# x of the third chunk loaded ahead of its A, and VectorE's and ScalarE's orders around B's halves and the ternary pieces

## Chip, cores and metric

The kernel runs on one core of a Trainium2 chip. The metric is the device time of one execution in microseconds (us); lower is better. Engines by their short names: PE is TensorE (matmul), DVE is VectorE, ACT is ScalarE, POOL is GpSimd, SP is SyncE, which here only issues DMAs. ACT issues DMAs too, between its own instructions.

## What is computed

x has 128 x 32 rows of 512. Each batch row picks one of 16 LoRA experts by `itok`. A gated FFN with a LoRA term in each of its three products is followed by a ternary-weight FFN on quantized activations, and x is added at the end:

```python
gate = x @ Wg.T + 0.5 * (x @ A_gate[e].T) @ B_gate[e].T      # up alike
act  = silu(gate) * up
y    = act @ Wd.T + 0.5 * (act @ A_down[e].T) @ B_down[e].T
# second FFN: weights rounded to -1, 0, 1 (times their mean), inputs to 8 bits per row
g, u = bitlinear(y, w_gate), bitlinear(y, w_up)
out  = x + bitlinear(square(relu(g)) * u, w_down)
```

## The kernel before

The 4096 rows are worked in 16 chunks of 256; chunks are counted as in the code, i = 0 to 15, so that the third is i = 2. Each chunk has eight batch rows and so eight experts. A float32 operand is split into two f16 halves, hi (made by ACT) and lo (made by DVE), and each product is three matmuls.

**A chunk of the first FFN.** `lora_a(i)` multiplies x by A. DVE turns the result into masked rows (`t_gu_rows`), PE transposes them (`turn_t_gu`, line 658) and DVE copies them back (`tst_gu_copy`). Then the gate and up products run in six "pairs" of 128-column tiles, each ending with matmuls against B (`lora_tile`, line 677). After a pair ACT does `silu`, DVE `act_pair`, POOL the lo half. Then come `down` of the first 128 rows, `lora_a_down`, `lora_a(i + 1)`, `down` of the other 128 rows, `turn_t_gu(i + 1)`, `down_lora` and, in chunks 0 to 2, the dense part of the next chunk's first pair. After that DVE scales the result (`d_scale`) and ACT rounds it (`y_round`), which sets the `ps_o` banks free for the third pair of the next chunk.

**What a chunk needs.** SP loads x (`load_x`), gathers A (`gather_a_gu`) and B (`gather_b`), and spreads B's halves into `b_gu` (`spread_b_gu`: two DMAs from `b_hi`, one from `b_lo`), in the order in which `body` on SP lists them; each step that must wait holds all those behind it. x and A of a chunk share one buffer, `x_stage`, except that A of chunks 0 and 1 goes to `a_gu_first`. Where A goes to `x_stage`, x of the next chunk is loaded only when both halves of A have been made (`held((s_agu_lo, i + 2))`, line 565). `split_x` on DVE makes x's halves. `a_gu_hi`, `a_d_hi`, `b_hi_next` on ACT and `a_gu_lo`, `a_d_lo`, `b_lo_part` on DVE make those of A, of A of the down product, and of B.

**The ternary weights.** They must be ready for the second FFN, whose first rows run in chunk 3 (`fresh=True`). They come in 20 pieces, 14 of gate and up and 6 of down, loaded by ACT's queue into 12 slots. In chunks 1 and 2 ACT sums their magnitudes (`abs_sum`). With the scales known (`weight_scales` in chunk 2, after the second pair) DVE scales and rounds each piece (`ternary_round`, line 1404) and ACT takes its sign (`ternary`, line 1073); a sign also issues the load that takes over the slot. `THIRD` is the order of the pieces; the last six in it are those of down. `ROUND_THIRD[n]` are the pieces done after pair n of chunk 2, and `ROUND_LATER` those after its last pair.

**Order.** Every engine runs its instructions in the order written, and the orders of chunks 0 to 3 are written out by hand: `first_body`, `second_body`, `third_body` and `body(3, fresh=True)` on ACT (from line 1085) and DVE (from line 1411). Chunks 4 to 14 are a loop, chunk 15 and a tail end the program.

Of the kernel before, what the change touches and what calls it, by code (L numbers as in the profile page):

```python
# [24 lines left out]
def adaln_ffn(nc, xc, x, itok, wgT, wuT, wdT, a_gu_all, a_d_all, b_all,  # L25
# [44 lines left out]
    B_ALL = B_GU + H  # L70
# [7 lines left out]
    with ExitStack() as ctx:  # L78
# [348 lines left out]
        ABS_FIRST, ABS_AHEAD = 4, 8  # L427
        ABS_SECOND = [(), (0, 1), (2, 3), (4, 5), (6, 7), (8, 9)]
        ABS_LATER, ABS_THIRD = range(10, 18), range(18, NP)
        ROUND_THIRD = [THIRD[0:0], THIRD[0:4], THIRD[4:6], THIRD[6:8], THIRD[8:8], THIRD[8:8]]  # L430
        ROUND_LATER = [THIRD[8:13], THIRD[13:NP]]

        DOWN_BESIDE = [2, 4, 5]
        assert len(ROUND_THIRD) == PAIRS
# [4 lines left out]
        def _(sp):  # L439
# [8 lines left out]
            def held(wait):  # L448
                sp.wait_ge(*wait)
                sp.sem_inc(s_passed, 1)  # L450
# [75 lines left out]
            expert = later  # L526
# [15 lines left out]
            def body(i, kept=None, fresh=False):  # L542

                if kept == 0:
                    expert = experts(i + 1)
                    held((s_xlo, i + 1))
                    gather_a_gu(expert, a_gu_in)
                held((s_o, TILES * i))
                spread_b_d((1,), b_lo)
                held((s_q, TILES * i))  # L550
                if kept is None and not fresh:
                    held((s_f, FSTEPS * (i - 1 - KEPT)))
                turn_q(qT if kept is None else qT_kept[kept])
                if kept != 0:
                    expert = experts(i + 1)
                held((s_blo, i + 2))
                gather_b(expert)
                if kept != 0:
                    held((s_xlo, i + 1))
                    gather_a_gu(expert, a_gu_in)  # L560
                if kept is None:
                    if not fresh:
                        held((s_out, 16 * TILES * (i - 1 - KEPT)))
                    load_xres(i - 1, xres, s_xres)
                held((s_agu_lo, i + 2))
                load_x(i + 1)
                held((s_gu, PAIRS * (i + 1)))
                held((s_bhi, i + 3))
                spread_b_gu(HI_LANES, b_hi)
                held((s_blo, i + 3))  # L570
                spread_b_gu(LO_LANES, b_lo)
                held((s_ad_lo, i + 1))
                if kept is None:
                    for s in range(TILES):
                        held((s_qh, TILES * (i - 1 - KEPT) + s + 1))
                        turn_qh(s)
                    store_y(i - 1, 0)
                    held((s_e, TILES * (i - KEPT)))
                gather_a_d(expert)
                if kept is None:  # L580
                    store_y(i - 1, 1)
# [387 lines left out]
        def _(act):  # L969
# [25 lines left out]
            def a_gu_hi(i):  # L995
                act.wait_ge(s_agu, 16 * CB * (i + 1))
                if not isinstance(i, int) or i > 0:
                    act.wait_ge(s_a, TILES * i)
                src = a_gu_first if isinstance(i, int) and i < 2 else x_stage[:, :, :].rearrange("p k n -> p (k n)")
                nc.scalar.activation(a_gu[:, 0].rearrange("p b k r -> p (b k r)"), src,  # L1000
                                     ACT.Copy, scale=W_SCALE).then_inc(s_agu_hi, 1)

# [29 lines left out]
            def abs_sum(n):  # L1032
                act.wait_ge(s_stage[slot_of(1, n)], 16 * arrivals(1, n))
                w = piece_view(1, n)

                to = w
                if n in LEFT:
                    act.wait_ge(s_agu_lo, 2)
                    act.wait_ge(s_abs, SECOND.index(n))
                    to = a_gu_first[0:w.shape[0], 0:w.shape[1]]  # L1040
                nc.scalar.activation(to, w, ACT.Abs, accum_out=wsum[0:w.shape[0], n:n + 1]).then_inc(s_abs, 1)
# [56 lines left out]
            def second_body():  # L1098
                y_round(0, 0)
                y_round(0, 1)  # L1100
                spread_b_d_hi(1)
                for at in range(ABS_FIRST, ABS_AHEAD):
                    load_piece(1, SECOND[at])
                for _, n, bank in LONE_STEPS:
                    abs_next(ABS_SECOND[n])
                    silu(1, n, bank)
                    if n == 2:
                        a_d_hi(1)
                        a_gu_hi(2)
                b_hi_next(2)  # L1110
                abs_next(ABS_LATER)

            def third_body():
                y_round(1, 0)
                y_round(1, 1)
                spread_b_d_hi(2)
                abs_next(ABS_THIRD)
                load_piece(2, THIRD[len(LEFT)])
                for _, n, bank in LONE_STEPS:
                    silu(2, n, bank)  # L1120
                    if n == 2:
                        a_d_hi(2)
                    if n == 4:
                        a_gu_hi(3)
                    for m in ROUND_THIRD[n]:
                        ternary(m)
                for m in ROUND_LATER[0]:
                    ternary(m)
                b_hi_next(3)
                for m in ROUND_LATER[1]:  # L1130
                    ternary(m)

            def body(i, fresh=False, last=False):
                y_round(i - 1, 0)
                y_round(i - 1, 1)
                spread_b_d_hi(i)
                done = i - 1 - KEPT
                for kind, n, bank in STEPS:
                    if kind == "p":
                        silu(i, n, bank)  # L1140
                        if n == 2:
                            a_d_hi(i)
                        if n == 4 and not last:
                            a_gu_hi(i + 1)
                    else:
                        relu_gate(FSTEPS * done + n, n, n % 2, bank, fresh=fresh and n < 2)
                        if n == 1 and not last:
                            b_hi_next(i + 1)
                        if n == NBLK:
                            h_round(TILES * done, hbuf[:, 0], 0)  # L1150
                h_round(TILES * done + 1, hbuf[:, 1], 1)
# [80 lines left out]
        def _(dve):  # L1232
# [9 lines left out]

            def a_gu_lo(i):
                dve.wait_ge(s_agu_hi, i + 1)
                src = a_gu_first if isinstance(i, int) and i < 2 else x_stage[:, :, :].rearrange("p k n -> p (k n)")
                lo_half(a_gu[:, 1].rearrange("p b k r -> p (b k r)"), src, W_SCALE,
                        a_gu[:, 0].rearrange("p b k r -> p (b k r)")).then_inc(s_agu_lo, 1)

# [162 lines left out]
            def first_body():  # L1411
                for _, n, bank in FIRST_STEPS:
                    act_pair(0, n, bank)
                    if n in DOWN_BESIDE:
                        weight_lo(NGU + DOWN_BESIDE.index(n))
                for m in range(NGU + len(DOWN_BESIDE), NP):
                    weight_lo(m)
                a_d_lo(0)
                split_x(1)
                a_gu_lo(1)  # L1420
                t_d_lanes(0, ps_t)
                b_lo_part(3, 0, B_ALL)
                t_gu_rows(1, 0)
                t_gu_rows(1, 1)
                tst_gu_copy(1)

            def second_body():
                d_scale(0, 0)
                d_scale(0, 1)
                q_store(0, 0)  # L1430
                q_store(0, 1)
                for _, n, bank in LONE_STEPS:
                    act_pair(1, n, bank)
                    if n == 2:
                        a_d_lo(1)
                        a_gu_lo(2)
                split_x(2)
                t_d_lanes(1)
                t_gu_rows(2, 0)
                t_gu_rows(2, 1)  # L1440
                b_lo_part(4, 0, B_ALL)
                tst_gu_copy(2)

            def third_body():
# [4 lines left out]
                for _, n, bank in LONE_STEPS:  # L1449
# [4 lines left out]
                        weight_scales()  # L1454
                    if n == 2:
                        a_d_lo(2)
                    if n == 4:
                        a_gu_lo(3)
                    for m in ROUND_THIRD[n]:
                        ternary_round(m)  # L1460
                split_x(3)
                for m in ROUND_LATER[0]:
                    ternary_round(m)
                t_d_lanes(2)
                t_gu_rows(3, 0)
                t_gu_rows(3, 1)
                b_lo_part(5, 0, B_ALL)
                tst_gu_copy(3)
                for m in ROUND_LATER[1]:
                    ternary_round(m)  # L1470

            def body(i, fresh=False, last=False):
# [7 lines left out]
                for kind, n, bank in STEPS:  # L1480
                    if kind == "p":
# [2 lines left out]
                            a_d_lo(i)  # L1484
                        if n == 4 and not last:
                            a_gu_lo(i + 1)
                    else:
                        h_block(FSTEPS * done + n, n, n % 2, bank, hbuf)
                        if n == 1 and not last:
# [206 lines left out]
```

## Time and profile before

| | |
|---|---|
| three runs | 1053.41, 1049.12, 1052.09 us; median 1052.09 |
| the profiled execution | 1050.69 us, its span 1048.8 us |
| mean granted TensorE clock | 0.995 of 2.4 GHz |
| busy share of the span: PE, DVE, ACT, POOL | 97%, 58%, 35%, 14% |
| chain that ended last, share by engine | PE 83%, DVE 4%, SP's queue 4%, DMA 3%, ACT 3% |
| DMA | 150.81 MB, mean 144 GB/s |

All times in the rows are us from the start of the span, in the profiled execution. A busy share says how much of the span an engine worked, not whether it was waited for. For that one reads what PE waited for, where in the span, and then the instructions of the releasing engines just ahead. The first 200 us, chunks 0 to 3, are the part in which the engines' orders differ from chunk to chunk.

### The profile page before, as it was taken

To read this page: it belongs to the slowest core of one execution; us is meant where nothing else is said; L and a number is where in the kernel's file an instruction comes from. 1 tells how busy PE (TensorE), PEld (TensorE's weight loads), DVE (VectorE), ACT (ScalarE), POOL (GpSimd) and SP (SyncE) were. 2 spreads that over 40 slices of the span, in tenths; PEclk is the share of its full clock that TensorE was granted. 3 is DMA by queue.
4 is the path that set the end of the run, shared out by engine and by line. 5 is a ranking of instruction groups with operands and counts; after the bars stand their busy time and mean duration, and the time that the engine had idled before them with its cause. 6 is when DMAs were issued, how large, how long until landed. Compare 5 with 4: busy or idle time off the path is not lost.

```text
span 1048.8 us, 25491 instructions
## 1 busy us (share of the span) xinstructions
PE 1021.8 (97%) x9899; PEld 711.7 (68%) x9899; DVE 608.4 (58%) x1356; ACT 367.1 (35%) x486; POOL 141.8 (14%) x104
## 2 busy tenths in 40 slices
PE   8799897999999999999999999999999999999997
PEld 7567674757668586775857668586675857768443
DVE  7663556583754827466383754837466383753586
ACT  5515544532414314141332414315142331412274
POOL 1402010111101011010111101011010111101050
PEclk9999999999999999999999999999999999999999
DMA  9969866644543463444545434463344445430233
GB/s 302 333 216 280 236 190 213 152 132 134 150 96 104 128 176 114 97 139 120 138 128 136 145 94 106 128 174 116 94 136 124 140 128 132 147 94 26 70 79 101
DMA packets 139405, 150.81 MB, mean 144 GB/s; under 512 B 72641, under 2 KB 112322, under 8 KB 137442
## 3 DMA queue, kind: packets, MB, share of 16 engines
q1 hardware_dynamic: 126482, 126.27, 44.3%
q10 hardware_dynamic: 12880, 23.96, 6.9%
q8 instruction: 29, 0.48, 0.2%
q14 instruction: 14, 0.11, 0.0%
HBM read 86.31 MB, written 8.39 MB: 90 GB/s over the span
## 4 chain that ended last, share of the span: by engine, by line
PE 83%; DVE 4%; SPq 4%; DMA 3%; ACT 3%; issue 2%; POOL 1%; ACTq 0%; POOLq 0%; DVEq 0%
PE ps_o L633 10%; PE ps_o L634 10%; PE ps_o L635 10%; PE ps_u L871 6%; PE ps_g L633 4%; PE ps_u L634 4%; PE ps_g L634 4%; PE ps_u L633 4%; PE ps_g L635 4%; PE ps_u L635 4%; PE ps_g L716 4%; PE ps_u L718 4%; DMA x_stage<-in_xc 1%; SPq L461 1%; PE ps_g L854 1%
## 5 line engine op out<-in xcount | busy, mean ns | idle before, releaser
L1623 POOL TENSOR_TENSOR act_area<-gact,act_area 128x512 f16<-128x512 f32 x96 | 122.4, 1275 | 846.3 <-DVE act_area L1347 846.3
L1344 DVE SCALAR_TENSOR_TENSOR gact<-ps_u,gact 128x512 f32<-128x512 f32 x64 | 43.8, 685 | 182.0 <-ACT gact L1054 182.0
L633 PE MATMUL ps_g<-x_hi,wg_hi 128*128 128x256 f16 x504 | 138.0, 274 | 0.5 <-DVE gact L1344 0.5
L633 PE MATMUL ps_o<-wd_both,act_area 128*128 128x512 f16 (+1 forms) x352 | 134.6, 382 | 3.9 <-DVE wd_both L1240 2.6
L634 PE MATMUL ps_g<-x_lo,wg_hi 128*128 128x256 f16 x504 | 137.9, 274 | 0.0
L635 PE MATMUL ps_g<-x_hi,wg_lo 128*128 128x256 f16 x504 | 137.9, 274 | 0.0
L633 PE MATMUL ps_u<-x_hi,wu_hi 128*128 128x256 f16 x504 | 137.4, 273 | 0.0
L635 PE MATMUL ps_u<-x_hi,wu_lo 128*128 128x256 f16 x504 | 137.4, 273 | 0.0
L634 PE MATMUL ps_u<-x_lo,wu_hi 128*128 128x256 f16 x504 | 137.4, 273 | 0.0
L635 PE MATMUL ps_o<-wd_both,act_area 128*128 128x512 f16 (+1 forms) x352 | 134.4, 382 | 0.0
L634 PE MATMUL ps_o<-wd_both,act_area 128*128 128x512 f16 (+1 forms) x352 | 134.3, 382 | 0.0
L1054 ACT ACTIVATE gact<-ps_g 128x512 f32<-128x512 f32 x64 | 37.7, 592 | 245.0 <-PE ps_u L681 239.1
L1045 ACT ACTIVATE rbuf<-ps_o,small 128x512 f32<-128x512 f32 x32 | 24.8, 776 | 159.6 <-DVE small L1330 159.6
L716 PE MATMUL ps_g<-w_area,qT 128*128 128x512 bf16 (+1 forms) x224 | 80.3, 361 | 0.0
L718 PE MATMUL ps_u<-w_area,qT 128*128 128x512 bf16 (+1 forms) x224 | 80.3, 361 | 0.0
L1240 DVE SCALAR_TENSOR_TENSOR b_lo<-b_raw,b_hi 128x3264 f16<-128x3264 f32 (+2 forms) x17 | 57.1, 3357 | 27.2 <-ACT b_hi L1021 26.9
L871 PE MATMUL ps_u<-w_area,qhT_area 128*128 128x512 bf16 (+1 forms) x297 | 66.6, 379 | 1.4 <-ACT qhT_area L1219 1.4
L633 PEld LDWEIGHTS ps_o<-wd_both,act_area 128*128 128x128 f16 (+1 forms) x352 | 34.6, 98 | 45.7 <-issue 4.6
L1070 ACT ACTIVATE stage<-stage,small 128x1376 f32<-128x1376 f32 x26 | 40.0, 1537 | 69.5 <-DVE small L1370 69.5
L635 PEld LDWEIGHTS ps_o<-wd_both,act_area 128*128 128x128 f16 (+1 forms) x352 | 34.5, 98 | 42.3 <-issue 1.1
L634 PEld LDWEIGHTS ps_o<-wd_both,act_area 128*128 128x128 f16 (+1 forms) x352 | 34.7, 99 | 38.5 <-issue 0.8
L633 PEld LDWEIGHTS ps_g<-x_hi,wg_hi 128*128 128x128 f16 x504 | 49.5, 98 | 10.9 <-issue 1.2
(243 smaller groups left out, 2115.9 us busy)
## 6 DMA issues: line engine op xcount, KB each, us to landing
b_raw<-in_b_all SPq DMA_DIRECT2D x120, 204.0 KB, 3.8
b_gu<-b_hi SPq DMA_DIRECT2D x30, 688.0 KB, 5.7
qhT_area<-in_a_d_all SPq DMA_DIRECT2D x128, 88.0 KB, 2.1
b_gu<-b_lo SPq DMA_DIRECT2D x15, 688.0 KB, 8.0
x_stage<-in_xc SPq DMA_DIRECT2D x15, 512.0 KB, 3.5
x_stage<-in_a_gu_all SPq DMA_DIRECT2D x112, 64.0 KB, 2.7
xres<-in_x SPq DMA_DIRECT2D x28, 256.0 KB, 2.8
out<-xres SPq DMA_DIRECT2D x28, 256.0 KB, 2.6
```

The source lines that it names most:

```text
L633: pe.matmul(psum_out, l_hi, r_hi, start=first, stop=False)
L634: pe.matmul(psum_out, l_hi, r_lo, start=False, stop=False)
L635: return pe.matmul(psum_out, l_lo, r_hi, start=False, stop=last)
L716: pe.matmul(gate[:, 0:c1 - c0], turned[:, s, k, :], w3g[:, k, c0:c1], start=(k == 0), stop=(k == KH - 1))
L718: mm = pe.matmul(up[:, 0:c1 - c0], turned[:, s, k, :], w3u[:, k, c0:c1], start=(k == 0), stop=(k == KH - 1))
L871: mm = pe.matmul(to[:, :], turned[0:K, k, :], w3d[0:K, k, :], start=(k == 0), stop=(k == KF - 1))
L1045: nc.scalar.activation(yq[:, s], ps_o[s][:, :], ACT.Identity, bias=magic[:, :], scale=dscale[:, s:s + 1]).then_inc(s_yr, 1)
L1054: nc.scalar.activation(gact[0:M, p % 2, 0:n].rearrange("p a n -> p (a n)"), banks[bank][0][0:M, 0:n * CH], ACT.Silu, scale=gate_unscale).t ...
L1070: nc.scalar.activation(h, h, ACT.Identity, bias=magic[:, :], scale=hscale[:, c:c + 1]).then_inc(s_hr, 1)
L1240: return v.scalar_tensor_tensor(out=dst, in0=src, scalar=scale, in1=hi, op0=ALU.mult, op1=ALU.subtract)
L1344: v.scalar_tensor_tensor(out=a, in0=banks[bank][1][0:M, 0:n * CH], scalar=gate_unscale * ACT_SCALE, in1=a, op0=ALU.mult, op1=ALU.mult).the ...
L1623: nc.gpsimd.tensor_tensor(act_lo[0:M, 2 * p:2 * p + n].rearrange("p a n -> p (a n)"), gact[0:M, p % 2, 0:n].rearrange("p a n -> p (a n)"), ...
```

## The change

x of chunk 2 is loaded ahead of chunk 2's A, which goes to `a_gu_first` as those of chunks 0 and 1 do. A of chunks 2 and 3 is split after the fourth pair instead of the third and the fifth. In chunk 2 six ternary pieces instead of eight are made between the pairs, eight after them, and the six of down move into chunk 3, two after each of its first three pairs. B's lo half moves ahead of other DVE work in chunks 0 and 2, B's hi half of chunk 3 ahead of the later pieces on ACT.

```diff
-        ROUND_THIRD = [THIRD[0:0], THIRD[0:4], THIRD[4:6], THIRD[6:8], THIRD[8:8], THIRD[8:8]]
-        ROUND_LATER = [THIRD[8:13], THIRD[13:NP]]
+        ROUND_THIRD = [THIRD[0:0], THIRD[0:3], THIRD[3:3], THIRD[3:5], THIRD[5:6], THIRD[6:6]]
+        ROUND_LATER = [THIRD[6:NGU], THIRD[NGU:NP]]
@@ SP, body: chunk 1 (kept == 0)
                     held((s_xlo, i + 1))
-                    gather_a_gu(expert, a_gu_in)
+                    load_x(i + 1)
+                    held((s_agu_lo, i + 1))
+                    gather_a_gu(expert, a_gu_first)
@@ SP, body, further down
-                held((s_agu_lo, i + 2))
-                load_x(i + 1)
+                if kept != 0:
+                    held((s_agu_lo, i + 2))
+                    load_x(i + 1)
@@ ACT a_gu_hi, DVE a_gu_lo
-                src = a_gu_first if isinstance(i, int) and i < 2 else x_stage...
+                src = a_gu_first if isinstance(i, int) and i < 3 else x_stage...
@@ ACT abs_sum, for the pieces that write to a_gu_first
-                    act.wait_ge(s_agu_lo, 2)
+                    act.wait_ge(s_agu_lo, 3)
@@ ACT and DVE, second_body
                     if n == 2:
                         a_d_hi(1)
+                    if n == 3:
                         a_gu_hi(2)
@@ ACT and DVE, third_body
-                    if n == 4:
+                    if n == 3:
                         a_gu_hi(3)
@@ ACT, end of third_body
+                b_hi_next(3)
                 for m in ROUND_LATER[0]:
-                    ternary(m)
-                b_hi_next(3)
-                for m in ROUND_LATER[1]:
                     ternary(m)
@@ ACT body and DVE body, after a pair n (DVE: ternary_round)
+                        if fresh:
+                            for m in ROUND_LATER[1][2 * n:2 * n + 2]:
+                                ternary(m)
@@ DVE, end of first_body
+                b_lo_part(3, 0, B_ALL)
                 t_d_lanes(0, ps_t)
-                b_lo_part(3, 0, B_ALL)
@@ DVE, end of third_body
                 split_x(3)
-                for m in ROUND_LATER[0]:
+                b_lo_part(5, 0, B_ALL)
+                for m in ROUND_LATER[0][0:4]:
                     ternary_round(m)
                 t_d_lanes(2)
                 t_gu_rows(3, 0)
                 t_gu_rows(3, 1)
-                b_lo_part(5, 0, B_ALL)
+                for m in ROUND_LATER[0][4:5]:
+                    ternary_round(m)
                 tst_gu_copy(3)
-                for m in ROUND_LATER[1]:
+                for m in ROUND_LATER[0][5:]:
                     ternary_round(m)
```

## Rows read from the trace of the kernel before

**Rows 1.** What PE waited for, 0 to 260 us: total, times, longest.

```profile
PE ps_g L681 <- DMA b_gu<-b_lo: 6.3, 2, 4.0
PE ps_x L651 <- DVE x_lo L1240: 4.1, 2, 3.2
PE ps_o L633 <- DVE wd_both L1240: 2.6, 1, 2.6
PE ps_o L633 <- ACT rbuf L1045: 1.3, 2, 1.1
PE ps_o L633 <- POOL act_area L1623: 1.2, 1, 1.2
```

**Rows 2.** PE's timeline: start, duration, instruction, idle before and releaser.

```profile
109.92 0.32 PE L651 MATMUL ps_x<-a_gu,x_hi 128*64 128x128 f16 x2 [3.21 <-DVE x_lo L1240]
...
171.01 0.28 PE L662 MATMUL ps_x<-id,gact 128*128 128x128 f16 x2
```

**Rows 3.** PE by stretch: length, busy (instructions), granted clock, DMA share, GB/s.

```profile
32.70:36.10 3.40, 2.91 (x61) 1.00 0.98 363
48.20:51.50 3.30, 3.30 (x10) 0.50 1.05 274
109.60:113.00 3.40, 3.08 (x36) 0.50 1.02 400
...
181.30:184.60 3.30, 3.30 (x28) 0.50 1.08 379
190.40:1015.00 824.60, 824.06 (x7930) 1.00 0.45 122
```

**Rows 4.** Chain of waits that ended last, 95 to 200 us: start, duration.

```profile
95.53 12.27 DMA x_stage<-in_xc
...
180.50 6.03 DMA stage<-in_fdT
```

**Rows 5.** SP's timeline, and the landing of line 455's DMAs from 137 us.

```profile
71.56 0.53 SPq L466 DMA_DIRECT2D b_gu<-b_lo  x1
...
79.86 4.69 SPq L455 DMA_DIRECT2D x_stage<-in_a_gu_all  x8
...
137.22 5.17 SPq L455 DMA_DIRECT2D x_stage<-in_a_gu_all  x8
...
DMA to landing us min/median/max: 3.3/4.3/4.9
```

**Rows 6.** DVE's timeline, 60 to 200 us.

```profile
64.55 0.23 DVE L1296 COPY gact<-ps_t 128x64 f32<-128x64 f32 x1 [6.64 <-PE ps_t L854]
...
109.69 0.22 DVE L1296 COPY gact<-ps_g 128x64 f32<-128x64 f32 x1
...
113.11 0.29 DVE L1274 COPY gact<-ps_x 128x128 f32<-128x128 f32 x1
...
115.24 3.55 DVE L1240 SCALAR_TENSOR_TENSOR b_lo<-b_raw,b_hi 128x3264 f16<-128x3264 f32 x1
...
134.17 1.18 DVE L1408 TENSOR_SCALAR w_area<-w_area,small 128x1024 f32<-128x1024 f32 x1
135.27 2.07 DVE L1408 TENSOR_SCALAR stage<-stage,small 128x1024 f32<-128x1024 f32 x3
...
156.02 1.22 DVE L1240 SCALAR_TENSOR_TENSOR a_gu<-x_stage,a_gu 128x1024 f16<-128x1024 f32 x1
```

**Rows 7.** ACT's timeline, 60 to 200 us.

```profile
146.88 1.15 ACT L1030 ACTIVATE w_area<-stage,small 128x1024 bf16<-128x1024 f32 x1 [3.33 <-DVE stage L1408]
...
149.63 0.60 ACT L1054 ACTIVATE gact<-ps_g 128x512 f32<-128x512 f32 x1 [0.47 <-ACT w_area L1030]
151.84 0.72 ACT L1030 ACTIVATE w_area<-w_area,small 128x512 bf16<-128x512 f32 x1 [1.61 <-DVE w_area L1408]
...
154.82 1.05 ACT L1000 ACTIVATE a_gu<-x_stage 128x1024 f16<-128x1024 f32 x1
...
169.37 2.91 ACT L1021 ACTIVATE b_hi<-b_raw 128x3264 f16<-128x3264 f32 x1
```

More of the change, by code:

```diff
@@ L998, in a_gu_hi @@
                     act.wait_ge(s_a, TILES * i)
-                src = a_gu_first if isinstance(i, int) and i < 2 else x_stage[:, :, :].rearrange("p k n -> p (k n)")
+                src = a_gu_first if isinstance(i, int) and i < 3 else x_stage[:, :, :].rearrange("p k n -> p (k n)")
                 nc.scalar.activation(a_gu[:, 0].rearrange("p b k r -> p (b k r)"), src,
@@ L1244, in a_gu_lo @@
                 dve.wait_ge(s_agu_hi, i + 1)
-                src = a_gu_first if isinstance(i, int) and i < 2 else x_stage[:, :, :].rearrange("p k n -> p (k n)")
+                src = a_gu_first if isinstance(i, int) and i < 3 else x_stage[:, :, :].rearrange("p k n -> p (k n)")
                 lo_half(a_gu[:, 1].rearrange("p b k r -> p (b k r)"), src, W_SCALE,
@@ L1435, in second_body @@
                         a_d_lo(1)
+                    if n == 3:
                         a_gu_lo(2)
@@ L1456, in third_body @@
                         a_d_lo(2)
-                    if n == 4:
+                    if n == 3:
                         a_gu_lo(3)
@@ L1486, in body @@
                             a_gu_lo(i + 1)
+                        if fresh:
+                            for m in ROUND_LATER[1][2 * n:2 * n + 2]:
+                                ternary_round(m)
                     else:
```

## Prediction

> **What bounds the kernel now.** Read the stretches of PE first, then what PE waited for, then the engines just ahead of each wait. From 190 us nearly to the end PE is busy 824.06 of 824.60 us at the full clock [rows 3]: the change does not touch that work, so it can win only ahead of it, and whatever PE wins there should go through to the end unchanged. Up to 190 us PE does wait [rows 1]. Five of those waits lie in the chunks that the change reorders: 3.2 us for x of chunk 2 (the longest of the two `ps_x` waits) and 0.9 for x of chunk 3 (the other: 4.1 less 3.2); 1.2 for the last lo halves that POOL makes in chunk 2; 4.0 for B's lo half of chunk 3; 1.1 for the rounding of chunk 2's result, with which DVE and ACT came late. That is 10.4 us. After the first and the fourth the granted clock stood at 0.50, which is 1.2 GHz, while PE worked 3.08 and 3.30 us [rows 3]; at 2.4 GHz this work takes half, so another 1.5 and 1.65 us. In all at most 13.55 us are to be had here. The waits before 60 us (2.6 and 2.3 us) are not touched.
>
> **Part 1: x of chunk 2.** The chain of waits shows its load taking 12.27 us from 95.53 on [rows 4]: it stands on SP's queue behind eight gathers of B. After the change it is issued in front of A, where before A's gather began at 79.86 [rows 5]. It even comes earlier, because of an edit that looks small: B's lo half of chunk 1 now precedes `t_d_lanes(0)` on DVE. DVE stood idle for 6.64 us before that step [rows 6], and the lo half takes 3.55, so it costs nothing there; if that idle time were gone, the 3.55 us would fall on `t_d_lanes(0)`, whose reader is PE. SP waits for this half (its spread left at 71.56 [rows 5]), and everything behind it on SP - the gather of A for the down product, x, A, the spread for the down product - moves ahead by up to 7 us; the transposes and B's gather behind them follow up to the point where SP waits for `q`. Even at the 12.27 us of before, x issued by 80 lands at 92, and DVE wants it after chunk 1's last pair, at about 100 (an estimate: PE is in the `down` that ends at 106.7). The `ps_x` wait of 3.2 us goes, and with it the 1.5 us at half clock: **4.7 us**. B of chunk 2 follows: its lo half started at 115.24, behind `t_d_lanes(1)` from 109.69 and `t_gu_rows(2)` from 113.11 [rows 6]. Now these start when PE has `lora_a_down` done, at 106.7, so the lo half starts at 106.7 + 3.42 + 2.13 = 112.3, that is 2.9 us earlier, while PE comes 4.7 us earlier. PE did not wait for it before, and I take no new wait (bounds 0 and 1.8).
>
> **Part 2: the order in chunk 2.** ACT and DVE now run A's halves of chunk 3 after the fourth pair. When does this A land? Its last gather left at 142.06 (137.22 + 5.17 less 0.33, one issue's length, an estimate from the eight in 5.17) and landed 3.3 to 4.9 us later, median 4.3 [rows 5]; SP now comes 2.9 us earlier, with B's lo half. I take 4.3 and get 143.4 (142.4 to 144.0). From there it is one chain, ACT and DVE in turn, each step in its written order:
> A's hi half 1.05 [rows 7] to 144.5; its lo half 1.22 [rows 6] to 145.7; the first rounded piece 0.69 (2.07 for three) to 146.4; two signs of 1.15, each with 0.47 for the load behind it [rows 7], to 149.6; then silu of pair 5, its product, a half-width piece rounded: 2.21 from the silu at 149.63 to the sign at 151.84 [rows 7], so 151.8; that sign 0.72 and its load 0.47 to 153.0; the last silu, half as wide, about 0.4 (estimate from 0.60), to 153.4. Now B's hi half of chunk 3, 2.91 [rows 7], to 156.3, and its lo half 3.55 to 159.9. Before, the two began at 169.37 and behind it. B's hi half thus starts at 153.4 instead of 169.37, 16 us earlier, while PE comes about 4 us earlier, so **the 4.0 us wait for it and the 1.65 at half clock go**, with some 8 us to spare.
> But the lo half stands now in front of `t_d_lanes(2)` and `t_gu_rows(3)`, and so do four pieces: one of 0.69 and three of half the width, about 1.9 together. From 159.9 this makes 161.8, then 3.42 and 2.13: 167.3. Queued behind it is `turn_t_gu(3)` on PE, and behind that `down_lora` and the next chunk. PE's turn came at 171.01 [rows 2]. Without the waits for x (4.7 and 0.9) and for POOL (1.2) PE would be there at 164.2. So **a new wait of about 3 us stands at the turn** (line 662), part of it perhaps still at POOL's last lo half, whose silu is in the same chain. Of the 6.8 us won up to here 171.01 - 167.3 = **3.7 us** are left.
>
> **Part 3: behind the turn.** In DVE's order the scaling of chunk 2's result no longer stands behind the six down pieces, one of which waited 6.03 us for its load [rows 4]. What is left ahead of it are four pieces, some 2.2 us, so it is done by 173, before PE has gone through a pair: **the 1.1 us wait goes**. The six pieces come back in chunk 3: five signs of 1.15, one of 0.72, two loads of 0.47, 7.4 us on ACT, and about 4.0 on DVE, in the time of three pairs. ACT works 35% of the span, so this fits, and I take 0; the bounds are 0 and 1.5 (below).
>
> **Sum.** 3.7 + 4.0 + 1.65 + 1.1 = 10.45 us, from 1050.69 to 1040.2. The median of the three runs stands 1.4 us above the profiled execution, inside their spread of 4.3, so I do not add it but let the upper end take it in.
>
> **The rivals.**
> *The clock falls at the turn.* After the wait of 2.3 us at 32.7 us (6.3 less 4.0) PE stayed at 1.00, after the one of 2.6 at 47.9 it was granted 0.50 [rows 1, 3]. My new wait lies in between or just above, if some of it stands at POOL's. Then 1.65 us come back: 1041.9.
> *The turn does not wait.* If A lands at its earliest and DVE gets to its rows before PE, all 13.55 us are won: 1037.1. The chain speaks against it: 2.13, 3.42 and 1.9 us stand on DVE behind B's lo half whenever A lands.
> *The pieces hold up chunk 3.* ACT's first relu there stands behind the sign of the last two pieces, and these behind a DVE step and loads that are issued only two pairs before. A rounding took 1.18 us beside a POOL subtraction and 0.69 alone [rows 6]; three pairs with 0.49 more each give 1.5 us, if none of it is covered: 1041.7. If a load is late by one landing of 6.03 us and the clock then falls for 1.65, 1047.9. Against it: the loads of all but two pieces are issued in chunk 2. On the 1.18 us, the Trainium skill, "SBUF — State Buffer", section "Who interferes with whom", says that such a VectorE operation and GpSimd share a pair of ports as an exclusive lock, so that the later one is blocked for the whole instruction; by that rule moving pieces beside POOL's subtractions costs up to 1.5 us, as in the sentence above, and the trace agrees with the 0.49.
> *The change does not do what it says.* If x of chunk 2 is still late, 4.7 us stay, though part of that the turn would have eaten: 1043.3 (3.1 us of it).
> *Slower.* ACT now stands waiting for A of chunk 3 one pair earlier, with silu of the last two pairs and all of B behind it. From 143.4 on each us that A lands later moves the turn by one. It decides at 10.45 us later, less 1.65 for the clock: 13 us from issue to landing. The slowest row, x behind the same B, had 12.27 [rows 4]. At 16 us it would be 1040.2 + 11.7 + 1.65 = 1053.6.
>
> **How the numbers follow.** Forecast 1040.2: 0.40. Clock fall at the turn: 0.25. No wait at the turn: 0.10. Chunk 3 held up: 0.14 (0.09 of it near 1041.7). x still late: 0.05. Slower: 0.06, two thirds of it past the bound. The range from 1036.0 to 1045.5 takes in the first, second and third case with the bounds of A's landing, the small form of the fourth and the fifth, and leaves out about 0.15. A measurement of this kernel can tell about 0.5%, 5.3 us, from no change, which is 1046.8 against the median. Below lies all but the late load in chunk 3 and the slower case: faster 0.88, within 0.08, slower 0.04.
>
> **What would show it.** Right: no `ps_x` wait at line 651 and no `ps_g` wait for `b_gu` after 40 us, x of chunk 2 issued near 72 to 80, a new wait of some 3 us at line 662 near 164 to 167 released by DVE, none by `rbuf` at 190. The part on the clock: one stretch at 0.50 after that turn, or none. Wrong: a wait of PE for `gact` in chunk 3, or a wait at line 662 that is nowhere. What would break the sum is a chain of ACT and DVE in chunk 2 that is longer than its steps, for instance a piece that has not landed when DVE comes to it.

## The result, and the profile after

| | before | after |
|---|---|---|
| median of six runs | 1051.95 us | 1044.1 us |
| lowest and highest | 1046.78, 1053.41 | 1040.66, 1045.38 |
| the profiled execution, its span | 1050.69, 1048.8 | 1040.66, 1038.8 |
| mean granted TensorE clock | 0.995 | 0.996 |

The change makes the kernel faster: ratio 0.9927, interval 0.9909 to 0.9944. By the medians it wins 7.85 us, between the two profiled executions 10.03. The forecast stood against the profiled one and said 10.45.

First what PE waits for, 0 to 260 us, in the changed kernel (total, times, longest). Its lines stand three lower: 633 is now 636, 662 is 665, 681 is 684.

```profile
PE ps_o L636 <- DVE wd_both L1245: 3.0, 2, 2.6
PE ps_g L684 <- DMA b_gu<-b_lo: 2.4, 1, 2.4
PE ps_x L665 <- DVE gact L1295: 1.6, 1, 1.6
...
PE ps_o L636 <- POOL act_area L1634: 0.9, 1, 0.9
...
PE ps_o L636 <- ACT rbuf L1048: 0.2, 1, 0.2
```

Against [rows 1] the two waits for x are gone, of the two for `b_gu` only the one at 32 us is left, and that for `rbuf` has shrunk from 1.1 to 0.2. New is 1.6 us at line 665, the turn. Then PE by stretch: length, busy (instructions), other engines, granted clock, DMA share, GB/s.

```profile
106.00:110.00 4.00, 4.00 (x74) 2.37 (x68) 3.18 (x17) 3.47 (x7) 0.00 (x0) 1.00 0.99 398
163.40:167.00 3.60, 2.00 (x15) 0.76 (x12) 3.36 (x17) 0.86 (x2) 0.00 (x0) 1.00 1.06 322
167.92:171.33 3.41, 3.41 (x19) 2.43 (x17) 2.90 (x12) 2.49 (x5) 0.00 (x0) 0.50 1.03 295
180.00:1005.00 825.00, 824.46 (x7938) 571.07 (x7936) 471.77 (x1070) 265.61 (x349) 100.60 (x79) 1.00 0.45 122
```

At 106 us, where before PE stood for x and then ran at half clock [rows 3], it now works without a gap. The half clock of chunk 3 has moved from behind the wait for `b_gu` to behind the turn. From 180 us on nothing has changed, as [rows 3] let expect. PE's timeline gives the two marks by which the rest is measured, the turn of chunk 3 and the first matmul of its third pair (start, duration, instruction, idle before and releaser):

```profile
166.36 0.40 PE L665 MATMUL ps_x<-id,gact 128*128 128x128 f16 x4 [1.60 <-DVE gact L1295]
...
180.33 0.27 PE L636 MATMUL ps_o<-x_hi,wg_hi 128*128 128x256 f16 x1
```

Before, the turn was at 171.01 [rows 2], and the third pair came behind its wait of 1.1 us:

```profile
190.35 0.28 PE L633 MATMUL ps_o<-x_hi,wg_hi 128*128 128x256 f16 x1 [1.12 <-ACT rbuf L1045]
```

So 4.65 us are won up to the turn and 5.37 between it and the third pair: together 10.02, the whole difference of the two profiled executions. SP's timeline shows what has been moved ahead:

```profile
63.49 0.53 SPq L466 DMA_DIRECT2D b_gu<-b_lo  x1
...
72.29 0.34 SPq L441 DMA_DIRECT2D x_stage<-in_xc  x1
72.89 3.95 SPq L455 DMA_DIRECT2D w_area<-in_a_gu_all  x8
...
133.98 5.11 SPq L455 DMA_DIRECT2D x_stage<-in_a_gu_all  x8
```

The spread of B's lo half of chunk 1 leaves 8 us earlier than in [rows 5], x of chunk 2 at 72.29 (before 95.53), and the gather of A of chunk 3 starts 3.2 us earlier. Last the chain from that A to the turn, on ACT and then on DVE (start, duration, idle before and what ended it in brackets):

```profile
142.45 1.06 ACT L1003 ACTIVATE a_gu<-x_stage 128x1024 f16<-128x1024 f32 x1 [3.37 <-DMA x_stage<-in_a_gu_all]
...
148.64 0.60 ACT L1057 ACTIVATE gact<-ps_g 128x512 f32<-128x512 f32 x1 [0.47 <-ACT w_area L1033]
...
152.32 2.91 ACT L1024 ACTIVATE b_hi<-b_raw 128x3264 f16<-128x3264 f32 x1
```

```profile
155.33 3.54 DVE L1245 SCALAR_TENSOR_TENSOR b_lo<-b_raw,b_hi 128x3264 f16<-128x3264 f32 x1
158.80 0.47 DVE L1413 TENSOR_SCALAR w_area<-w_area,small 128x512 f32<-128x512 f32 x1
159.19 1.53 DVE L1413 TENSOR_SCALAR stage<-stage,small 128x512 f32<-128x512 f32 x3
160.65 0.21 DVE L1301 COPY gact<-ps_g 128x64 f32<-128x64 f32 x1
...
164.06 0.29 DVE L1279 COPY gact<-ps_x 128x128 f32<-128x128 f32 x1
...
165.97 0.33 DVE L1295 TENSOR_TENSOR gact<-gact 128x32 f16<-128x32 f32 x2
```

ACT stands 3.37 us for A; from its landing at 142.45 to the turn it is 23.9 us, in which ACT or DVE has a next step in hand nearly all the time. B's hi half begins at 152.32, before at 169.37 [rows 7].

### The profile page after: what moved, and what is told of

The parts are those of the page before. It is cut to its first block, busy times and chain, and to the rows that moved or that the text cites. A ratio compares the mean times of both kernels' runs of the same rounds, so it can differ in the third digit from the quotient of the medians.

```text
span 1038.8 us, 25491 instructions
## 1 busy us (share of the span) xinstructions
PE 1019.9 (98%) x9899; PEld 710.8 (68%) x9899; DVE 607.8 (59%) x1356; ACT 367.2 (35%) x486; POOL 143.6 (14%) x104
## 4 chain that ended last, share of the span: by engine, by line
PE 87%; DVE 4%; SPq 4%; DMA 2%; issue 1%; ACT 1%; POOL 0%; ACTq 0%; DVEq 0%
PE ps_o L636 10%; PE ps_o L637 10%; PE ps_o L638 10%; PE ps_u L874 6%; PE ps_g L636 5%; PE ps_u L636 5%; PE ps_u L637 5%; PE ps_u L638 5%; PE ps_g L637 5%; PE ps_g L638 5%; PE ps_g L719 4%; PE ps_u L721 4%; PE ps_g L857 2%; SPq L461 1%; PE ps_o L719 1%
```

## Experiments

All times are medians over five rounds, beside runs of the kernel before on the same chip. The first four shared a chip, the next four another, the last three a third; the medians of before there are 1051.43, 1050.25 and 1051.14.

**e1: the changed kernel again**, unaltered.

> The changed kernel once more, unaltered, for a second trace. The traced execution of it (1040.66 us) is the lowest of its six runs, 3.4 us below their median. Theory A (what varies is early, where DMA landings gate the order): a trace near 1044 us differs from the first one ahead of 180 us, by a longer wait at the turn or for POOL, or by another stretch at half clock, and PE is busy all but 1 us of 190 to 1000 us as before. Theory B (what varies is spread over the loop): up to 180 us the two traces agree within 0.5 us and the 3 us lie in the loop or the tail.

1042.84 us, ratio 0.991 (0.989 to 0.993). Two rows of its trace, ACT's and PE's timelines, answer to those above:

```profile
146.36 1.06 ACT L1003 ACTIVATE a_gu<-x_stage 128x1024 f16<-128x1024 f32 x1 [5.16 <-DMA x_stage<-in_a_gu_all]
```

```profile
170.28 0.40 PE L665 MATMUL ps_x<-id,gact 128*128 128x128 f16 x4 [1.62 <-DVE gact L1295]
```

A landed 3.9 us later than in the first trace and the turn came 3.9 us later: the distance is again 23.9. 2.1 us of the delay were there before the changed part (PE began `lora_a(1)` at 66.28, in the first trace at 64.17), most of the rest arose on SP: the transposes took it 3.77 us (2.83), B's gather 6.38 (5.46). The wait at the turn is the same 1.6 us, yet the clock stayed at 1.00 behind it.

**e2: x and A of chunk 2 alone**, with B's lo half of chunk 1 ahead; B, A of chunk 3 and the pieces stand as in the kernel before. Of the diff against the changed kernel, the pieces:

```diff
-        ROUND_THIRD = [THIRD[0:0], THIRD[0:3], THIRD[3:3], THIRD[3:5], THIRD[5:6], THIRD[6:6]]
-        ROUND_LATER = [THIRD[6:NGU], THIRD[NGU:NP]]
+        ROUND_THIRD = [THIRD[0:0], THIRD[0:4], THIRD[4:6], THIRD[6:8], THIRD[8:8], THIRD[8:8]]
+        ROUND_LATER = [THIRD[8:13], THIRD[13:NP]]
```

> The kernel before with the x and A part alone (x of chunk 2 ahead of its A, A in its own buffer and split after the fourth pair of chunk 1, B's lo half of chunk 1 ahead on DVE); the orders of chunk 2 and 3 stay as before. Theory of the prediction: the 3.2 us wait for x and the 1.5 us at half clock go and nothing gives them back, since the chain of chunk 2 starts from PE's second pair and moves with it: 4.7 us below the kernel before, and the waits of 1.2 (POOL), 0.9 (x of chunk 3), 4.0 (B) and 1.1 us (rounding) stay. Rival: chunk 2's ACT and DVE are bound by landings that do not move, so those waits grow and at most 2 us are left.

1047.75 us, ratio 0.9958 (0.9942 to 0.9973): 3.7 us won. The wait for x of chunk 2 and its half clock are gone, B's 4.0 us with the half clock behind it and the 1.0 for `rbuf` are still there. The term of 4.7 lies inside this run's interval, which is 2.8 to 6.1 us; by the median the part does a little less.

**e3: B's halves of chunk 3 back** behind the pieces and the rows; all else changed.

```diff
-                b_hi_next(3)
-                for m in ROUND_LATER[0]:
+                for m in ROUND_LATER[0][0:5]:
+                    ternary(m)
+                b_hi_next(3)
+                for m in ROUND_LATER[0][5:]:
                     ternary(m)
@@ DVE
-                b_lo_part(5, 0, B_ALL)
-                for m in ROUND_LATER[0][0:4]:
+                for m in ROUND_LATER[0][0:5]:
                     ternary_round(m)
                 ...
                 t_gu_rows(3, 1)
-                for m in ROUND_LATER[0][4:5]:
-                    ternary_round(m)
+                b_lo_part(5, 0, B_ALL)
```

> The changed kernel with B's halves of chunk 3 put back: hi behind five pieces on ACT, lo behind the rows of the turn on DVE. Theory: B's early place took away a wait of 4.0 us and 1.65 us at half clock, and made the wait of 1.6 us at the turn with a stretch at half clock behind it. With the old order the turn does not wait (rows ready at about 163.5, PE there at 164.5), PE waits about 4 us for B's lo half near 170 and has one stretch at half clock: 2 to 3 us slower than the changed kernel, not 5.7. Rival: the turn's wait is not B's doing (it stays 1.6 us), and the kernel is 5 to 6 us slower.

1046.38 us, ratio 0.9941 (0.9918 to 0.9964): 3.5 us slower than e1. PE by stretch (columns as above):

```profile
172.40:176.30 3.90, 0.33 (x4) 0.05 (x1) 3.34 (x13) 2.93 (x5) 0.00 (x0) 1.00 0.99 314
176.40:183.10 6.70, 5.86 (x43) 4.49 (x44) 4.13 (x6) 2.96 (x4) 1.59 (x1) 0.50 1.03 230
```

The turn no longer waits (its rows are ready at 165.35, PE comes at 166.45), and PE stands 4.5 us for B instead, with 6.7 us at half clock around the end of that wait, where one stretch of about half that length was expected. The wait at the turn is thus what B's earlier place costs, and the exchange pays.

**e4: the turn's rows ahead of the four pieces** on DVE.

```diff
                 b_lo_part(5, 0, B_ALL)
-                for m in ROUND_LATER[0][0:4]:
-                    ternary_round(m)
                 t_d_lanes(2)
                 t_gu_rows(3, 0)
                 t_gu_rows(3, 1)
-                for m in ROUND_LATER[0][4:5]:
+                for m in ROUND_LATER[0][0:5]:
                     ternary_round(m)
```

> The changed kernel with the four ternary pieces that stand between B's lo half and the rows of the turn moved behind them; nothing else. Theory: they hold the turn by 1.9 us, so its wait of 1.6 us goes, and with it the stretch at half clock that follows it (1.7 us): 3.3 us faster, no wait at line 665 over 0.2 us, clock 1.00 from 52 us to the tail. Rival: the half clock there is not due to this wait: then it stays, and 1.6 us are won. Second rival: signs come later, so ACT rounds chunk 2's result too late for the third pair (PE's wait for rbuf grows from 0): nothing won.

1045.73 us, ratio 0.9938 (0.9918 to 0.9959), 2.9 us slower than e1 instead of faster. Its waits of PE:

```profile
PE ps_o L636 <- POOL act_area L1632: 3.6, 3, 2.4
...
PE ps_g L636 <- DVE stage L1358: 1.9, 1, 1.9
```

The wait at the turn is gone, and two others come. DVE has the rows of the turn ready at 168.15, 22.0 us behind A's landing and so 1.9 us nearer to it, as expected. But PE comes only at 170.09, held up by the second of the new waits and the half clock behind it, so this trace does not show that the edit alone removes the wait. 1.9 us stand in chunk 3 at the first rows of the second FFN: the last two signs come at 195.63 (191.43 in the first trace of the changed kernel), and the relu behind them at 197.30 (193.10). Of these 4.2 us PE itself is 2.05 later (its third pair begins at 182.38 instead of 180.33), and 2.15 are left for the new order. This is the rival "the pieces hold up chunk 3", by the order of the signs instead of by a load. The other, 2.4 us for POOL's last lo half, is not the edit's: A landed at 146.1 here, and ACT and DVE come to the last pair's silu and product only behind it; 6.7 us at half clock followed. So the trace can't price the four pieces at the turn alone.

**e5: A of chunk 3 split after the fifth pair**, as in the kernel before; all else changed. ACT's `a_gu_hi(3)` and DVE's `a_gu_lo(3)`:

```diff
-                    if n == 3:
+                    if n == 4:
                         a_gu_hi(3)
```

> The changed kernel with A of chunk 3 split after the fifth pair, as in the kernel before, instead of the fourth; nothing else. In four traces of the new orders that A landed at 142.4 to 146.3 us and ACT stood waiting for it with the silus of the last two pairs behind it. Theory: that wait is what sets the turn of chunk 3 and PE's waits for POOL. Now two signs and the fifth silu run before A has landed, so the last silu comes about 2 us earlier, the waits of PE for POOL in chunk 2 (0.9 us in the first trace, 2.5 in the second) go, the turn waits 0 to 1 us, and the kernel is 2 to 4 us faster than the changed one. Rival: x of chunk 3 now lands later and PE waits for it (the 0.9 us wait at the lora matmuls comes back): no gain.

1038.84 us, ratio 0.9892 (0.9873 to 0.9911), its runs within 1.8 us. It beats both kernels. POOL's wait is gone, the turn's is 0.7. Shown with e11, below, beside the changed kernel on one chip.

**e6: e5, and in chunk 3 the pieces ahead of `a_d_lo`** on DVE.

```diff
                         act_pair(i, n, bank)
+                        if fresh:
+                            for m in ROUND_LATER[1][2 * n:2 * n + 2]:
+                                ternary_round(m)
                         if n == 2:
                             a_d_lo(i)
```

> As the kernel with A of chunk 3 after the fifth pair, and in chunk 3 the last two pieces are rounded ahead of A's lo half for the down product (2.60 us) on DVE instead of behind it. Theory: in the first trace PE needed the first relu's product at 195.20 and DVE had it at 195.06, so one late load makes a wait there (1.9 us in the run with the rows first). With the swap the signs come some 1.6 us earlier and no wait of PE for that product is left, whatever the landings: equal to the unswapped one where that has no such wait, up to 2 us faster where it has.

1039.92 us, ratio 0.9897 (0.9878 to 0.9916): the same as e5 within the intervals. On which side of `a_d_lo` the pieces stand makes no difference that these runs show.

**e7: the six pieces of down back** at the end of chunk 2.

```diff
-        ROUND_LATER = [THIRD[6:NGU], THIRD[NGU:NP]]
+        ROUND_LATER = [THIRD[6:NP], THIRD[NP:NP]]
```

> The changed kernel with the six pieces of down back at the end of chunk 2, behind the other eight; nothing else. Theory: the scaling of chunk 2's result on DVE stands again behind a load of the last piece, which can be issued only after the sign of its slot's former piece (about 173) and lands 4 to 6 us later: rounding of the second half at about 182 to 184, where PE wants its bank at 180: a wait for rbuf of 2 to 4 us, perhaps with half clock behind it, so 2 to 5 us slower than the changed kernel. Rival: the third pair's bank is free in time and the move of the six pieces was worth nothing.

1045.15 us, ratio 0.9955 (0.994 to 0.9971), by the medians 2.6 us slower than e8, the nearest to the changed kernel on this chip; the intervals of the two overlap, so the trace is the firmer evidence. ACT's last signs end at 180.4 and the rounding comes behind them (start, duration):

```profile
178.69 1.76 ACT L1033 ACTIVATE w_area<-stage,small 128x1024 bf16<-128x1024 f32 x2 [1.00 <-DVE stage L1413]
180.36 0.76 ACT L1048 ACTIVATE rbuf<-ps_o,small 128x512 f32<-128x512 f32 x1
```

PE waits 2.4 us for it ahead of the third pair. So the move of the pieces is worth more in the new order than the 1.1 us that [rows 1] had, as PE now comes to the third pair 9 us earlier.

**e8: B's lo half of chunk 1 back** behind `t_d_lanes(0)`.

```diff
-                b_lo_part(3, 0, B_ALL)
                 t_d_lanes(0, ps_t)
+                b_lo_part(3, 0, B_ALL)
```

> The changed kernel with B's lo half of chunk 1 put back behind the small steps of the down product on DVE; nothing else. Theory: SP comes to x of chunk 2 about 7 us later (80 instead of 72), but x still lands by 93 and DVE wants it at 99; A of chunk 2 lands by 93, where ACT wants it at 90: no new wait of PE, equal to the changed kernel within 0.5 us. Rival: without the 7 us the load of B of chunk 2 comes late as well, and PE waits for x or for B in chunk 2: 1 to 4 us slower.

1042.54 us, ratio 0.9931 (0.9908 to 0.9953). SP issues x of chunk 2 at 81.12 instead of 72.29, and no wait for it comes: while x stands ahead of its A, this edit neither wins nor costs anything that the runs show.

**e9: x and A of chunk 2 as before**, B's lo half of chunk 1 still ahead.

```diff
                     held((s_xlo, i + 1))
-                    load_x(i + 1)
-                    held((s_agu_lo, i + 1))
-                    gather_a_gu(expert, a_gu_first)
+                    gather_a_gu(expert, a_gu_in)
@@
-                if kept != 0:
-                    held((s_agu_lo, i + 2))
-                    load_x(i + 1)
+                held((s_agu_lo, i + 2))
+                load_x(i + 1)
@@ ACT a_gu_hi(2), DVE a_gu_lo(2)
-                    if n == 3:
                         a_gu_hi(2)
```

The buffer from which A's halves are made, and the wait of `abs_sum` for it, go back with this (not printed).

> The changed kernel with x and A of chunk 2 as before: A goes to the shared buffer, is split after the third pair, and x is loaded behind it and behind B's gathers. B's halves and the ternary pieces stay in the new order. Theory of the forecast: PE waits some 3 us for x of chunk 2 again and works 3 us at half clock, 4.7 us; of this the turn of chunk 3 would have eaten 1.6 (its measured wait), so the kernel is about 3.1 us slower than the changed one, 4 to 5 us faster than the kernel before, and the wait at the turn is gone or under 0.5 us. Rival 1: the parts add up, and the x part that measured 3.7 us alone is missing in full; 3.7 to 4.7 us slower than the changed one, with the wait at the turn still there, since A of chunk 3 comes later too. Rival 2: the reordering of B and of the pieces carries nothing by itself; the kernel stands at the time of the one before.

1042.38 us, ratio 0.9922 (0.9909 to 0.9935): the changed kernel on this chip has 1043.45 (e10). All three expectations missed: no wait for x came back. SP's and DVE's timelines:

```profile
82.24 5.44 SPq L461 DMA_DIRECT2D b_raw<-in_b_all  x8
93.00 0.37 SPq L441 DMA_DIRECT2D x_stage<-in_xc  x1
```

```profile
101.78 0.70 DVE L1263 TENSOR_SCALAR x_hi<-x_stage 128x1024 f16<-128x1024 f32 x1 [1.78 <-DMA x_stage<-in_xc]
```

x is issued only 2.5 us earlier than before, but B's gather, which before ended right ahead of it, went out 7 us earlier: x needs 8.8 us instead of the 12.27 of [rows 4] and is there at 101.8, while PE comes at 107.4. Issued ahead of B's gather, x lands within 3.3 us (the first trace) and 4.6 (e8). That B's gather is what makes x slow is read from these four traces side by side; no run changes it alone. Either of two edits is thus enough to remove this wait: x ahead of its A (e8), or B's lo half ahead of `t_d_lanes(0)` (e9). The second was not run by itself in the kernel before.

**e10: the changed kernel once more, e11: e5 once more**, on one chip.

> The changed kernel, unaltered, beside the next run on the same chip. 1042.5 to 1044.5, ratio near 0.992; the turn of chunk 3 starts 24 us (23.9 to 24.0) after A's last gather has landed, whenever that is. Rival: the turn keeps another distance in this execution, so the 24 us of the runs so far were a coincidence.

> A of chunk 3 split after the fifth pair, as in the kernel before, all else as in the changed kernel; now beside the changed kernel on one chip. Theory: ACT and DVE no longer stand waiting for A's landing with the last silus behind them; 3 to 4 us faster than the changed kernel, POOL's wait gone, the turn's wait under 1 us. Rival: the distance of the first comparison was that of two chips, and here the two kernels are within 1 us.

e10 1043.45 us (runs 1039.68 to 1045.53), ratio 0.9936 (0.9922 to 0.995); e11 1039.2 us (1037.56 to 1039.66), ratio 0.9887 (0.9871 to 0.9904), from four runs. The slowest run of e11 is as fast as the fastest of e10. ACT's timeline of e11:

```profile
143.51 1.15 ACT L1033 ACTIVATE w_area<-stage,small 128x1024 bf16<-128x1024 f32 x1 [2.37 <-DVE stage L1413]
...
146.69 0.60 ACT L1057 ACTIVATE gact<-ps_g 128x512 f32<-128x512 f32 x1 [0.47 <-ACT w_area L1033]
147.19 1.05 ACT L1003 ACTIVATE a_gu<-x_stage 128x1024 f16<-128x1024 f32 x1
...
152.40 2.91 ACT L1024 ACTIVATE b_hi<-b_raw 128x3264 f16<-128x3264 f32 x1
```

A landed at 145.5, but ACT made two signs and a silu first and took A at 147.19 without a wait. B's hi half begins at 152.40, as in the first trace of the changed kernel, where A had landed 3.1 us earlier; the turn comes at 166.45, with a wait of 0.71. In e10 A landed at 143.14 and the turn came at 167.05, 23.9 us later again.

## Why the prediction was right, and where it was not

Three executions of the changed kernel have a trace (times in us):

| | before | first | e1 | e10 |
|---|---|---|---|---|
| PE begins `lora_a(1)` | 64.43 | 64.17 | 66.28 | 64.45 |
| ACT takes A of chunk 3 | 154.82 | 142.45 | 146.36 | 143.14 |
| turn of chunk 3 | 171.01 | 166.36 | 170.28 | 167.05 |
| from `lora_a(1)` to the turn | 106.58 | 102.19 | 104.00 | 102.60 |
| third pair of chunk 3 | 190.35 | 180.33 | 182.58 | 179.35 |
| won at the turn | | 4.65 | 0.73 | 3.96 |
| won behind it | | 5.37 | 7.04 | 7.04 |
| the profiled execution | 1050.69 | 1040.66 | 1042.72 | 1039.68 |

**What bounds the kernel.** Right. The gain at the third pair is, within 0.2 us, the gain of the whole execution: 10.02 of 10.03, 7.77 of 7.97, 11.00 of 11.01.

**Part 1.** The wait for x is gone, x left at 72.29, and B's lo half of chunk 2 began at 112.06 where 112.3 was worked out. By itself the part gave 3.7 for 4.7 (e2). That the edit on B's lo half "looks small" and only brings x's issue ahead was too little: without x ahead of its A the wait goes by it as well (e9).

**Part 2, and the step that missed.** The chain is right: from A's landing to the turn 23.9 us were summed up, and 23.9 is what all three traces show; in the first each single step is within 0.2 us. B's wait and its half clock went. The new wait at the turn was to be 3 us, part of it at POOL: it is 1.6 at the turn and 0.9, 2.5 and 1.8 at POOL.

The term that was mis-sized is the landing of A on which the chain hangs, "I take 4.3 and get 143.4 (142.4 to 144.0)". It was 142.45, 146.36 and 143.14. Its spread was taken from the landing times of one execution (3.3 to 4.9 us), which hold: from the last issue to the landing it was 3.7, 4.3 and 4.0. What varied is when SP gets there: its last gather left at 138.7, 142.0 and 139.1. The 3.7 us won at the turn are therefore 0.7 to 4.65. Not all of that spread belongs to the change. In e1 PE is 1.85 us behind the kernel before already at `lora_a(1)`, ahead of every wait that the change moves. Counted from there, A lands 0.7 us earlier, 1.1 later and 0.3 earlier than was taken, and the three executions win 9.8, 9.8 and 11.0 us in all.

That the first trace comes within 0.5 us of the forecast is partly luck: it won 0.95 us more than was forecast at the turn and 1.4 less behind it, where the clock fell. It is also the fastest of its six runs. By the medians 7.85, 8.6 (e1) and 7.7 (e10) are won for the 10.45. The trace of e1 is close to its median; of the 2.5 us that it lacks, 1.85 stand ahead of `lora_a(1)`, and the turn gives 1.1 less and what lies behind it 0.5 more than forecast. The slower runs of the changed kernel have no trace, and what makes up their time stays open.

What ACT's standing for A costs is shown by e5 and e11. From `lora_a(1)` to the turn they take 100.2 us each, 2.0 to 3.8 less than the three traces of the changed kernel. By the medians on one chip e11 is 4.25 us faster than e10, and its runs spread over 2.1 us instead of 5.85; the two traces lie only 0.6 apart, as that of e10 is its fastest run, with an early landing.

**Part 3.** The 1.1 us wait went to 0.2; the scaling was done at 171.0 (by 173 was said). The six pieces cost nothing, as taken. Behind the turn 4.0 + 1.65 + 1.1 = 6.75 us were forecast, and 7.04 measured where the clock stayed up. But the price of two roundings beside POOL was too low: 0.49 us per pair was taken, and 1.18 was paid in each of the first two, 2.4 in all where 1.5 was to be the bound. Behind the third pair the roundings stand clear of POOL. DVE's and POOL's timelines in chunk 3 of the first trace:

```profile
176.59 2.32 DVE L1413 TENSOR_SCALAR stage<-stage,small 128x1024 f32<-128x1024 f32 x2
...
190.65 1.14 DVE L1413 TENSOR_SCALAR stage<-stage,small 128x1024 f32<-128x1024 f32 x2
```

```profile
176.75 1.60 POOL L1634 TENSOR_TENSOR act_area<-gact,act_area 128x512 f16<-128x512 f32 x1 [22.43 <-DVE act_area L1352]
...
196.19 1.16 POOL L1634 TENSOR_TENSOR act_area<-gact,act_area 128x512 f16<-128x512 f32 x1 [6.94 <-DVE act_area L1352]
```

Two roundings take 1.14 us alone and 2.32 around a POOL subtraction, which itself takes 1.60 instead of 1.16. Read one after the other: a rounding of 0.57, POOL's 1.16, the second rounding of 0.57, together 2.30. The lock of the Trainium skill, "SBUF — State Buffer", section "Who interferes with whom", by which the later of the two is fully blocked for the whole instruction, fits these rows: DVE pays POOL's whole 1.16 us per pair. The 0.49 came from a rounding that began at 134.17, 0.53 us behind POOL's subtraction of 1.16 (at 133.64), so that only the rest of it was left to pay. The price is covered here, by little: the product that DVE makes behind the last signs was done at 195.06, and PE's first matmul that needs it began 0.14 us later.

**The rivals.** The clock fell at the turn in the first trace, 3.41 us of work at 0.50, and 5.37 instead of 7.04 us were won behind it, 1.67 less, the 1.65 of that rival. In e1, e7, e8 and e10 the same wait of 1.6 us left the clock at 1.00, in e9 it fell. The rival was priced right, and nothing in the profile of before could tell whether it comes. "The turn does not wait" did not happen; e11, whose turn waits 0.7 us, wins 11.9 us on its chip where this rival priced 13.55. "The pieces hold up chunk 3" did not happen in the changed kernel; e4 shows it, with the last signs 2.15 us later against PE's third pair. "x is still late" did not happen, and its price was added wrongly: a new wait of 3.1 us at the turn would have eaten 3.1 of the 4.7 us, not 1.6, which gives 1041.8. "Slower" named the right mechanism, "each us that A lands later moves the turn by one": e1 shows it, with turn and landing both 3.9 us later than in the first trace, far from the 10 that would decide.

## What to carry to other kernels

Where a change puts a wait for a DMA ahead of a chain that ends on the critical engine, the landing is worth its spread over several executions, not over the transfers of one; the cheap cure is to leave the wait where the engine comes later than nearly every landing (e5: one pair later, 4 us). Two edits that remove the same wait do not add up, so undo each by itself before crediting either: x ahead of its A won 3.7 us together with the one step of B's lo half, and taken out of the whole change again it cost nothing. And a step taken out of a chain goes somewhere: the pieces that e4 took from ahead of the turn came back as late signs in the next chunk.

## What the runs showed of the hardware

A wait of 1.6 us, with the same matmuls behind it, was followed by 3.41 us at half clock in two traces (the first, e9) and by none in four (e1, e7, e8, e10); waits of 2.4 and 4.5 us were followed by 6.7 us of it (e4, e3), while in e10 waits of 2.3 and 2.6 us in the first 60 us were followed by none. At PE's first wait for `b_gu`, near 33 us, the clock stayed up behind waits of 2.3 to 3.0 us in nine traces and fell behind 2.1 (e4), 2.8 (e9), 3.5 (e5) and 3.6 (e11). So the length of the wait alone does not tell whether the clock falls.

SP's own time to issue the same two transposes of chunk 2 was 2.64 us before and 2.83, 3.25 and 3.77 in three executions of the changed kernel, and the eight gathers of B behind them took it 5.46 to 6.38. The two transposes of chunk 1 took 3.31 us before and 8.06 in e8: the issue of DMAs, not only their landing, moves a chain by microseconds.
